# New places for row subtractions and unit transposes in the orders of TensorE and ScalarE, and a last select in two parts

**Profile.** One profiled execution on the slowest core, in us unless ns is written; L12 is line 12 of the kernel. 1 busy time (PEld: TensorE's weight loads), 2 busy tenths in 40 slices (PEclk: granted clock), 3 DMA queues, 4 the chain that ended last, 5 costly groups with the idle time before them and its releaser, 6 DMA issues.

```text
span 232.7 us, 3167 instructions; the slowest of 8 cores (230.4 to 232.7 us)
## 1 busy us (share of the span) xinstructions
PE 193.1 (83%) x1121; PEld 111.1 (48%) x1121; DVE 201.9 (87%) x313; ACT 137.1 (59%) x134; POOL 162.3 (70%) x149
## 2 busy tenths in 40 slices
PE   0004979999999999977985799999999968997984
PEld 0003546455444545645863589545554524443441
DVE  4898899689998999994999965989999999999941
ACT  8438696998877935856346245575638155254230
POOL 8593099947765975698599278999397975979000
PEclk9999999999999999999999799999999999999999
DMA  5999998899999100000000100110001000010111
GB/s 79 303 335 330 337 289 251 252 267 312 335 339 288 54 4 0 3 0 3 0 0 7 41 0 3 45 45 0 4 0 45 12 33 4 0 45 0 48 45 45
DMA packets 13507, 24.45 MB, mean 105 GB/s; under 512 B 2736, under 2 KB 3760, under 8 KB 12976
## 3 DMA queue, kind: packets, MB, share of 16 engines
q1 hardware_dynamic: 13488, 24.19, 33.3%
HBM read 22.09 MB, written 2.10 MB: 104 GB/s over the span
## 4 chain that ended last, share of the span: by engine, by line
PE 52%; DVE 26%; issue 9%; ACT 7%; DMA 4%; SPq 1%; DVEq 0%; ACTq 0%
PE acc L954 23%; DVE leaf L705 16%; DVE st L735 4%; PE tp L878 4%; DMA xs<-x 4%; PE acc L966 3%; PE acc L967 3%; PE acc L968 3%; ACT area L509 3%; DVE mk L684 2%; PE acc L984 2%; PE acc L986 2%; PE acc L985 2%; PE tp L903 2%; PE tp L885 2%
## 5 line engine op out<-in xcount | busy, mean ns | idle before, releaser
L337 POOL TENSOR_SCALAR leaf<-b,lutd,lut 128x1024 f32<-128x1024 uint8 x113 | 134.1, 1198 | 34.1 <-DVE leaf L705 24.4
L705 DVE COPY_PREDICATED leaf<-mk,leaf 128x1024 f32<-128x1024 uint8 (+1 forms) x119 | 143.2, 1246 | 7.5 <-POOL leaf L337 4.2
L954 PE MATMUL acc<-area,q_area 128*128 128x512 f16 x256 | 61.5, 385 | 0.6 <-ACT area L459 0.5
L954 PEld LDWEIGHTS acc<-area,q_area 128*128 128x128 f16 x256 | 25.2, 99 | 30.0 <-issue 1.7
L459 ACT ACTIVATE area<-area,par,der 128x2048 uint8<-128x2048 f32 x16 | 33.3, 2090 | 2.9 <-DMA area<-ctx 2.9
L475 ACT ACTIVATE area<-tp 128x1024 f16<-128x1024 f32 (+1 forms) x9 | 8.4, 929 | 30.4 <-PE tp L878 30.4
L984 PE MATMUL acc<-area 128*128 128x512 f16 x64 | 24.3, 379 | 0.7 <-ACT area L479 0.7
L985 PE MATMUL acc<-area 128*128 128x512 f16 x64 | 24.3, 379 | 0.0
L986 PE MATMUL acc<-area 128*128 128x512 f16 x64 | 24.3, 379 | 0.0
L878 PE MATMUL tp<-ident,leaf 128*128 128x128 f32 x128 | 16.9, 274 | 4.9 <-DVE leaf L705 4.1
L966 PE MATMUL acc<-area,wT_lower 128*128 128x256 f16 x64 | 18.2, 285 | 2.5 <-ACT area L509 2.5
(11 more groups left out here) (119 smaller groups left out, 261.8 us busy)
## 6 DMA issues: line engine op xcount, KB each, us to landing
area<-ctx SPq DMA_DIRECT2D x16, 1024.0 KB, 10.3
xs<-x SPq DMA_DIRECT2D x4, 1024.0 KB, 13.2
out<-q_area SPq DMA_DIRECT2D x8, 256.0 KB, 2.1
qw<-planes SPq DMA_DIRECT2D x4, 256.0 KB, 6.5
lut<-lut SPq DMA_DIRECT2D x1, 64.0 KB, 3.4
par<-par SPq DMA_DIRECT2D x1, 3.0 KB, 3.0
bia<-bias SPq DMA_DIRECT2D x1, 4.0 KB, 13.6
```

Source lines behind the costliest of these rows:

```text
L337: G.tensor_scalar(leaf[:, i] if i else first_leaf(n), b0_bytes(n), lutd[:, n // 2, i:i + 1], lut[:, n // 2, 2 * i:2 * i + 1], ALU.mult, AL ...
L705: V.copy_predicated(L[dst][:, part], mk_bytes[:, bit - 1, part], L[src][:, part]).then_inc(selected, 1)
L954: last = T.matmul(bank(c, t), q1T[:, t, k], q2[:, c % 2, k], start=k == 0, stop=k == KT - 1)
```

**Starting point.**

| | before |
|---|---|
| median of 3 executions | 234.5 us (234.26 to 235.62) |
| profiled execution, its time | 234.67 us |
| its span, slowest core | 232.7 us (all cores 230.4 to 232.7) |
| PE busy | 193.1 us (83%) |
| DVE busy | 201.9 us (87%) |
| POOL busy | 162.3 us (70%) |
| ACT busy | 137.1 us (59%) |
| DVE leaf selects, line 705 | 119, 143.2 us |
| POOL leaves, line 337 | 113, 134.1 us |

**Reference program.**

```python
def fake_quant(x, scale, zp):
    q = jnp.clip(jnp.round(x / scale + zp), 0, 255)
    return (q - zp) * scale

def dequant_kbit(qweight, lut, bit):      # plane p holds bit p of each weight's index
    idx = sum of bit p of every weight << p
    return jnp.take_along_axis(lut, idx, axis=1)

# x (2, 1024, 2048), ctx (2, 2048, 2048)
x = x + tanh(g_xattn) * matmul(fake_quant(layernorm(x)), fake_quant(ctx))
h = layernorm(x)
y = where(norm(h) > 64, h @ w8.T, h @ w4.T) + bias     # w4 = dequant_kbit(qweight, lut4, 4)
x = x + tanh(g_ffn) * y
```

**Modification.** PE transposes unit 5 ahead of the last `ffn_pair` of the first row pair, and unit 6 ahead of the first one of the second pair; ACT's copies of these units follow. The subtraction and transposes of row parts around the last piece of the context product take new places. The transposes of unit 8 come one half unit earlier (half 8) and those of unit 12 two later (half 22). ACT copies x1 tiles at fixed places. DVE does five select steps ahead of the second normalisation, where it did three before and one inside. The last select of the last unit's second half is done in two parts of 256 columns, which PE and ACT treat as parts of their own; the semaphores of the weights count in steps of 256 columns.

```diff
-FILL_AFTER = {9: 8, 12: 9, 15: 10, 18: 11, 20: 12, 24: 13, 26: 14, 28: 15}
-SUBTRACT_AFTER = {8: 7} | {half + 1: m for half, m in FILL_AFTER.items() if m != UNITS - 1}
+FILL_AFTER = {8: 8, 12: 9, 15: 10, 18: 11, 22: 12, 24: 13, 26: 14, 28: 15}
+SUBTRACT_AFTER = {half + 1: m for half, m in FILL_AFTER.items() if m != UNITS - 1}
-X1_AFTER = {0: (0, 1), 2: (2, 3), 3: (4, 5), 5: (6, 7)}
+X1_AFTER = {5: (6, 7)}
-X1_OUT_AFTER = {5: (0, 1), 6: (2, 3), 7: (4, 5), 8: (6, 7)}
+X1_OUT_AFTER = {8: (6, 7)}
...
@@ ScalarE
             n_high(4)
+            w_high(5)
+            w_low(5)
+            n_low(4)
             n_high(5)
-            n_low(4)
+            n_high(6)
             n_low(5)
-            n_high(6)
+            n_low(6)
             n_high(7)
-            n_low(6)
             n_low(7)
             act.wait_ge(bias_in, 16)
-            for n in range(PAIRED + 1, LAST - 1):
+            w_high(6)
+            w_low(6)
+            x1_copy(0)
+            x1_copy(1)
+            y_scale(0)
+            w_high(7)
+            leaves(9)
+            w_low(7)
+            x1_copy(2)
+            x1_copy(3)
+            y_scale(1)
+            x1_copy(4)
+            x1_copy(5)
+            for n in range(2 * PAIRED, LAST - 1):
                 unit_step(n)
...
-            for v in (slice(0, 4), slice(4, 8)):
-                w_high(LAST, v)
-                w_low(LAST, v)
+            w_high(LAST, LAST_PARTS[0])
+            w_low(LAST, LAST_PARTS[0])
+            w_high(LAST, LAST_PARTS[1])
+            w_high(LAST, LAST_PARTS[2])
+            w_low(LAST, LAST_PARTS[1])
+            w_low(LAST, LAST_PARTS[2])
@@ VectorE
-                choose(0, 3, 4, results=6)
+                if n == LAST and part.start:
+                    middle = (part.start + part.stop) // 2
+                    choose(0, 3, 4, results=6, part=slice(part.start, middle))
+                    choose(0, 3, 4, results=6, part=slice(middle, part.stop))
+                else:
+                    choose(0, 3, 4, results=6)
...
             mean_n(PAIRS[1])
-            some(3)
-            normal_n(5, PAIRS[1], lambda: some(1))
+            some(5)
+            normal_n(5, PAIRS[1], lambda: None)
@@ TensorE
-            x1_piece(3, 3, p1)
+            x1_piece(3, 3, p1[:1])
+            n_subtract(1)
             n_fill(2)
-            n_subtract(1)
+            x1_piece(3, 3, p1[1:])
             n_fill(3)
...
             ffn_pair(2, p0)
             n_fill(4)
+            w_fill(5)
             ffn_pair(3, p0)
+            w_subtract(5)
+            n_subtract(4)
             n_fill(5)
-            n_subtract(4)
             n_fill(6)
             n_subtract(5)
+            n_subtract(6)
             n_fill(7)
-            n_subtract(6)
             n_subtract(7)
-            for n in range(PAIRED):
-                ffn_pair(n, p1)
-                if n % 2 == 0:
-                    w_fill(5 + n // 2)
-                else:
-                    w_subtract(5 + n // 2)
-                for o in X1_AFTER.get(n, ()):
-                    x1_fill(o)
+            w_fill(6)
+            ffn_pair(0, p1)
+            w_subtract(6)
+            x1_fill(0)
+            x1_fill(1)
+            ffn_pair(1, p1)
             w_fill(7)
+            ffn_pair(2, p1)
+            w_subtract(7)
+            x1_fill(2)
+            x1_fill(3)
+            ffn_pair(3, p1)
+            x1_fill(4)
+            x1_fill(5)
```

More of the change, by code:

```diff
@@ L48 @@
 BATCHES = OT // 2
+HALF_UNITS = (slice(0, 4), slice(4, 8))
+LAST_PARTS = (slice(0, 4), slice(4, 6), slice(6, 8))
+LAST_SELECTS = {4: 0, 6: SELECTS, 8: SELECTS + 1}
 EPS = 1e-5
@@ L234, in w_banks @@
         def w_banks(v):
+            if v == LAST_PARTS[2]:
+                v = slice(0, 2)
             return tp[:, :, :].rearrange("p v (k m) -> p (v k) m", m=P)[:, v]
@@ L333, in leaf_made @@
                     if n >= AHEAD:
-                        pool.wait_ge(w_full, 2 * (n - AHEAD) + 2)
+                        pool.wait_ge(w_full, 4 * (n - AHEAD) + 4)
                 elif n:
@@ L411, in leaves @@
                     if i == 0 and n >= AHEAD:
-                        act.wait_ge(w_full, 2 * (n - AHEAD) + 2)
+                        act.wait_ge(w_full, 4 * (n - AHEAD) + 4)
                     if i:
@@ L473, in w_high @@
             def w_high(n, v=slice(0, 8)):
-                act.wait_ge(w_full, 2 * n + v.stop // 4)
-                A.activation(w_blocks(n, v, 0), w_banks(v), ACT.Copy).then_inc(w_hi, (v.stop - v.start) // 4)
+                act.wait_ge(w_full, 4 * n + v.stop // 2)
+                A.activation(w_blocks(n, v, 0), w_banks(v), ACT.Copy).then_inc(w_hi, (v.stop - v.start) // 2)
             def w_low(n, v=slice(0, 8)):
-                act.wait_ge(w_rest, 2 * n + v.stop // 4)
-                A.activation(w_blocks(n, v, 1), w_banks(v), ACT.Copy).then_inc(w_out, (v.stop - v.start) // 4)
+                act.wait_ge(w_rest, 4 * n + v.stop // 2)
+                A.activation(w_blocks(n, v, 1), w_banks(v), ACT.Copy).then_inc(w_out, (v.stop - v.start) // 2)
             def unit_step(n):
-                if PAIRED + 1 < n <= EARLY:
+                if 2 * PAIRED < n <= EARLY:
                     w_low(n - 1)
@@ L697, in made, with choose @@
                         dve.wait_ge(pool_leaf_made, pool_made(n, i))
-                def choose(dst, bit, src, fresh=(), results=0):
+                def choose(dst, bit, src, fresh=(), results=0, part=part):
                     for i in fresh:
@@ L863, in r_subtract, with w_fill @@
                 T.matmul(tp[:, 0], negative[:, :], r_hl[:, :], start=False, stop=True, skip_group_check=True).then_inc(r_rest, 1)
-            def w_fill(n, halves=range(2)):
-                for v in halves:
-                    pe.wait_ge(selected, SELECTS * (n + 1 + (v if n == LAST else 0)))
+            def w_fill(n, parts=HALF_UNITS):
+                for v in parts:
+                    pe.wait_ge(selected, SELECTS * (n + 1) + (LAST_SELECTS[v.stop] if n == LAST else 0))
                     if n == 0:
@@ L871, in w_fill, with w_subtract @@
                         pe.wait_ge(n_lo, 4)
-                    elif n == PAIRED + 1:
+                    elif n == PAIRED + 2:
                         pe.wait_ge(n_lo, 8)
                     if n:
[L876 to L886, removed]
+                        pe.wait_ge(w_out, 4 * n + 2 if v == LAST_PARTS[2] else 4 * (n - 1) + (v.stop + 3) // 4 * 2)
+                    for i, k in enumerate(range(v.start, v.stop)):
+                        last = T.matmul(w_banks(v)[:, i], first_leaf(n)[:, k * P:(k + 1) * P],
+                                        ident32[:, :], start=i == 0, stop=True, is_transpose=True, skip_group_check=True)
+                    last.then_inc(w_full, (v.stop - v.start) // 2)
+            def w_subtract(n, parts=HALF_UNITS):
+                for v in parts:
+                    pe.wait_ge(w_hi, 4 * n + (v.stop // 2 if n == LAST else 4))
+                    T.matmul(w_banks(v), negative[:, :], w_blocks(n, v, 0),
+                             start=False, stop=True, skip_group_check=True).then_inc(w_rest, (v.stop - v.start) // 2)
             def n_fill(n):
@@ L891, in n_fill @@
                 if n == 1:
-                    pe.wait_ge(w_out, 2 * PAIRED)
+                    pe.wait_ge(w_out, 4 * PAIRED)
                 elif n == 5:
-                    pe.wait_ge(w_out, 2 * PAIRED + 2)
+                    pe.wait_ge(w_out, 4 * PAIRED + 8)
                 elif n % ROWS == 0:
@@ L962, in ffn_pair @@
                 pe.wait_ge(n_lo, 4 if pair[0] == 0 else 8)
-                pe.wait_ge(w_out, 2 * n + 2)
+                pe.wait_ge(w_out, 4 * n + 4)
                 for k in range(8 * h, 8 * h + 8):
@@ L979, in ffn @@
                 for v in range(2):
-                    pe.wait_ge(w_out, 2 * n + v + 1)
+                    pe.wait_ge(w_out, 4 * n + (3 if n == LAST and v else 2 * v + 2))
                     for k in range(8 * h + 4 * v, 8 * h + 4 * v + 4):
+                        if n == LAST and k == 8 * h + 6:
+                            pe.wait_ge(w_out, 4 * n + 4)
                         w = wT(o)[:, k]
@@ L987, in ffn @@
                         if n == LAST - 1 and v == 1 and k == 8 * h + 5:
-                            w_subtract(LAST, (0,))
+                            w_subtract(LAST, LAST_PARTS[:1])
                         if 2 * n + v in SUBTRACT_AFTER and k == 8 * h + 4 * v + 1:
                             w_subtract(SUBTRACT_AFTER[2 * n + v])
-                        if n == LAST and v == 0 and k == 8 * h + 1:
-                            w_fill(LAST, (1,))
+                        if n == LAST and k == 8 * h + 2:
+                            w_fill(LAST, LAST_PARTS[1:2])
                     if h == 1 and v == 1:
@@ L995, in ffn @@
                     if n == LAST and v == 0:
-                        w_subtract(LAST, (1,))
+                        w_fill(LAST, LAST_PARTS[2:])
```

(3 more changed lines are left out.)

**Predicted.** DVE's selects and PE's transposes and products, handing work to each other, were taken as the bound; 1.3 + 1.5 + 3 + 0.5, about 6.3 us, under DVE's 6.4 us, gave 234.5 - 6.3 = 228.2 us, range 225.8 to 231.6 us.

**Outcome.** New time over old: 0.9842, so faster.

| | before | after |
|---|---|---|
| median of 10 executions | 235.74 us | 231.84 us |
| ratio of the times | | 0.9842 (95% interval 0.9814 to 0.9871) |
| profiled execution, its time | 234.67 us | 232.01 us |
| its span on the slowest core | 232.7 us | 230.0 us |

The change makes the kernel 1.6% faster, about 3.9 us by the medians of ten; against the 234.5 us from which the forecast was worked out it is 2.7 us, as between the two spans. The forecast was 228.2 us, with a range up to 231.6 us.

The account below looks back on a forecast made before the run.

Parts of the forecast that it names:

- The main cause of the gain: Unit 5's transposes near 117 us end POOL's idling before unit 8; DVE reaches the last units 5.4 and about 1 us earlier.
- The step that failed: Unit 12's transposes behind unit 11 no longer wait for a select; most of PE's 4.1 us goes, 3 us booked.
- PE's head start: Unit 5's transposes and subtraction fall into idle time ahead of unit 4, 1.3 us; start of units 4 on, 1.5 us.
- the low clock: PE's clock of 0.72 between 128 and 134 us probably stays, as PE still waits for ACT before it.
- The finer last select: Behind unit 14's transposes, in PE's fixed 16.9 us, it should save the 0.7 us wait for ACT; 0.5 us booked.
- the three terms: PE's 1.3 + 1.5 us to the start of units 4 on, 3 us of select waits, 0.5 us at the last select.
- The way to a slower kernel: ACT's unit 5 copies delay the second row tiles 2 us or more, paired products start later; 235.5 us; slower 0.05.

**Why the forecast of 228.2 us was wrong.**

The kernel became 1.6% faster mainly because the transposes of unit 5 free a buffer some 17 us earlier, so that POOL and DVE no longer wait. It fell short of the forecast mainly because the later place of unit 12 made PE wait 2.7 us for a copy of ACT.

**The main cause of the gain was forecast rightly.** Before, POOL stood idle 5.77 us until 135.22 us, because the first leaf of unit 8 reuses a buffer that the transposes of unit 5 free, and PE did these at 134 us. With them ahead of the last product of the first row pair POOL goes straight on, and DVE's waits for POOL from 127 us on are gone. On a core that kept the full clock DVE ended unit 14 at 206.16 us, 6.24 us earlier than the 212.40 us on the slowest core before; 6.4 us had been forecast. On the slowest core it was 3.5 us (208.92 us), as DVE waited 2.1 us for late leaves of ACT. The 6.24 us hold some clock too: before, a low stretch at 128 us made the transposes of unit 5 late, and a core without it ended unit 14 at 210.16 us, so that 4.0 us are left there. With that leaf alone held back to 136 us, everything else as changed, the kernel took 234.9 us and not 231.84 us; beside the kernel before this is a ratio of 0.9926 for 0.9842, about half of the gain. With unit 12 in its old place as well, where DVE's start counts in full, holding the leaf cost 5.8 us (234.33 for 228.56 us).

**The step that failed is the place of unit 12.** The forecast moved unit 12's transposes behind unit 11, saw that PE's 2.65 us wait for its selects would go, and booked 3 us of the 4.1 us that PE waited for DVE. It did not follow ACT's order. There the leaves of unit 14 and the copy of output tile 4 stand behind the copies of unit 12, and the product of unit 12 needs the bank that this copy frees. Two half units of 2.6 us later, the copy ended after 200 us, and PE waited 2.7 us for it on all eight cores; DVE waited 2.1 us for the leaves of unit 14 on the slowest core, 1.3 to 1.4 us on five others and not at all on the two whose clock had been full until then. From unit 11's transposes to unit 14's PE took 29.3 us before and 28.3 us after (a row of each at unit 11):

```profile
183.17 1.04 PE L878 MATMUL tp<-ident,leaf 128*128 128x128 f32 x8
...
181.81 1.04 PE L907 MATMUL tp<-ident,leaf 128*128 128x128 f32 x8
```

So 1.0 us was saved where 3 were booked. With unit 12 put back to its old place alone the kernel took 228.56 us, 3.3 us less. Of these the wait itself explains 2.7 us at most, and 2.4 us are shown on cores with one low stretch of the clock in both kernels; the rest goes with the second low stretch that the slowest core of the changed kernel had and no core of the other. That this kernel landed near the forecast of 228.2 us is thus in part luck. The wait for the select would not have come back on the slowest core, since with DVE's head start unit 12 was ready in time (at most 0.75 us of it came, on cores at full clock). Both entries interact: in the kernel before, the late place of unit 12 changed nothing (ratio 0.9977, interval 0.9938 to 1.0016), because DVE set unit 14's start anyway.

**PE's head start was sized rightly, but the low clock was not.** The forecast booked 1.3 us for unit 5's transposes and subtraction in idle time and 1.5 us for an earlier start of the later units, for which it named no source: 2.8 us, with the one low stretch of the clock kept. Unit 9's transposes start at 164.91 us before and at 163.40 us after on the slowest core, only 1.5 us earlier; there the granted clock was 0.72 twice, from 104 to 110 and from 128 to 134 us. On cores that up to then had the same single stretch in both kernels they start 2.4 us earlier (164.27 and 161.87 us on core 6, low at 104 us) and 2.8 us earlier (164.43 and 161.59 us on core 4, low at 128 us). So the re-ordering gave about what was booked, and a second stretch took 1.3 us of it back on the core that counts.

**The finer last select was booked too high.** 0.5 us was forecast; with the select whole again the kernel took 228.84 us against 228.56 us, and the traces show 0.1 us: from the transposes of unit 14 to DVE's work behind the last matmul 16.86 us before (212.46 to 229.32) and 16.74 us after (210.06 to 226.80). On the slowest core the three terms thus gave 1.5 + 1.0 + 0.1 us, nearly all of the 2.7 us between the spans, where 2.8 + 3 + 0.5 us had been booked.

**The way to a slower kernel, that unit 5's copies on ACT delay the second row pair by 2 us, did not come.** PE reached the later units earlier, not later.

**What to carry to other kernels.**

An entry in one engine's order moves everything behind it in the orders of the engines that answer: before a matmul group is moved later, list what the copying engine does behind its copies (here two leaves and the release of a PSUM bank), and who waits for those. A wait removed by one edit may be free to carry while another engine is the limit, and cost nearly in full once that limit is lifted, so edits that act on both engines are to be tried apart and together. Where the time is that of the slowest core and the cores differ in clock, compare cores of equal clock before a difference is put down to the edit. A buffer that is freed by work which itself has been ready for long is the first place to look: here moving eight transposes, 0.9 us together, ahead made DVE's last units 3.5 us earlier on the slowest core and 6.2 us on one at full clock.

**What the runs showed of the hardware.**

The eight cores run the same program, yet differ in how often PE's clock falls to its lower level. In 11 executions of the changed kernel cores with a mean clock of 0.998 to 1.0 had a median span of 226.9 us, those at 0.991 to 0.993 about 228.4 us, and those at 0.983 or 0.984 about 229.9 us: each stretch costs 1.5 us. The slowest core was one with two stretches in 8 of these 11 executions, so the metric pays for the unluckiest of eight cores. In the timeline of core 2 PE had idled 0.68 and 1.23 us for ACT before the first stretch, and the spacing of its 256-column matmuls doubles, then returns (start us, modelled duration):

```profile
103.86 0.60 PE L940 MATMUL tp<-area,negative 128*128 128x512 f16 x2 [0.68 <-ACT area L511]
105.70 0.28 PE L995 MATMUL acc<-area,wT_lower 128*128 128x256 f16 x1 [1.23 <-ACT area L515]
...
109.30 0.42 PE L995 MATMUL acc<-area,wT_lower 128*128 128x256 f16 x1
109.51 0.42 PE L996 MATMUL acc<-area,wT_lower 128*128 128x256 f16 x1
...
110.87 0.27 PE L995 MATMUL acc<-area,wT_lower 128*128 128x256 f16 x1
110.97 0.27 PE L996 MATMUL acc<-area,wT_lower 128*128 128x256 f16 x1
```

0.21 us from start to start is the level of 1.2 GHz; the eleven starts from 110.87 to 111.96 us lie 0.11 us apart, the level of 2.4 GHz. The two idle times don't decide it: core 3 had the same two, and its clock stayed full. The Trainium skill, "TensorE: Matmul & The Clock Gate", section "Wait — 56ns, not 53.3ns?", gives the spacing as columns over 1.2 GHz at the low level, and columns over 2.4 GHz and 2.5 ns more at the full one: 213 and 109 ns for 256 columns, an estimate that this trace agrees with.

A longer wait of PE can bring such a stretch as well. On core 7 of the changed kernel it starts right behind the 2.71 us wait for the bank, where the 512-column matmuls follow each other 0.43 us apart in place of 0.22 us:

```profile
197.46 0.61 PE L1015 MATMUL acc<-area 128*128 128x512 f16 x1 [2.71 <-ACT q_area L503]
...
198.29 0.63 PE L1017 MATMUL acc<-area 128*128 128x512 f16 x1
198.72 0.63 PE L1015 MATMUL acc<-area 128*128 128x512 f16 x1
```

Two of eight cores fell there. All eight fell behind this wait with the first leaf of unit 8 held back, and with unit 12 alone moved in the kernel before. With unit 12 in its old place, without such a wait, the clock of none was low between 136 and 224 us. So a wait of this length can cost its own time and a low stretch behind it.

A stretch costs only where PE is the later engine. With unit 12 back in its place, where DVE and PE reach unit 14 nearly together, the spans no longer follow the clock. Three cores of that kernel, with their mean clocks:

```profile
core 2: 226.2 us, clock 1.000
...
core 4: 226.0 us, clock 0.991
core 5: 226.8 us, clock 0.992
```

A core with one low stretch ended before one with none. Why the same order brings no, one or two stretches on different cores stays open.
